# The first weight product of the dense experts as three fp32r products of high and low parts

## The chip, the core and the metric

The kernel runs on one core of a Trainium2 chip. The core has a matrix engine (TensorE, PE in the profile; its weight loads are listed as PEld), a vector engine (VectorE, DVE), an engine for activation functions (ScalarE, ACT), a general one (GpSimd, POOL), and SyncE (SP), which here only issues DMA transfers. The engines run their own programs and wait for one another through semaphores. The metric is the device time of one execution in microseconds; less is better.

## The reference

Four layers, each a cross attention on a long context and a feed-forward part, are applied to x, 16 sequences of 56 tokens of 128 numbers (896 tokens). The change concerns the feed-forward parts with experts: both inner layers of layer 0 and the one of layer 2. Their core is

```python
def _ffn(h, w1, b1, w2, b2):
    return jax.nn.gelu(h @ w1 + b1, approximate=False) @ w2 + b2
...
out = jnp.zeros_like(h)
for e in range(E):                       # E = 8 experts, w1[e] 128x512, w2[e] 512x128
    out = out + _ffn(h, w1[e], b1[e], w2[e], b2[e]) * cw[..., e:e + 1]
```

Layer 0 weighs each token's two best experts by a softmax (its second inner layer chooses by sequence), and all other weights cw are zero. Layer 2 has no biases, and each expert takes a fixed number of tokens by their score. Everything is in float32.

## The kernel before

The kernel computes all eight experts for all 896 tokens and lets the zero weights drop what isn't chosen. `stage_experts` does that and is called three times: twice from `layer0_ffn`, once from `layer2_ffn`. All stages run one after the other; each is a block in which the five engines run their programs, and the next block begins when all have ended.

Within the stage the tokens lie transposed in `ht` (128 features x 896 tokens; the trace calls it sb_zt). Weights are double buffered: `w1s[j]` and `w2s[j]`, where j is the expert's number modulo 2 (the trace calls all of them sb_w).

- TensorE: `up(e)` multiplies the first weight by the tokens, in four blocks f of 128 hidden units; each block fills one of two pairs of PSUM banks, in two products of 448 columns (L1820). `down(e)` multiplies the activations by the second weight, 8 token tiles x 4 blocks (L1830). The program is up(0), and then in step e: up(e+1), down(e). So behind down(e-1) comes up(e+1), and behind that down(e).
- ScalarE: in step e four Gelus (L1872), each from a pair of PSUM banks into `g`. TensorE may refill a pair when its Gelu is done (`gelu_done`).
- VectorE: before the loop, in stages with biases, it copies the transposed combine weights (L1881) and adds a product of them with the second bias (L1884), for which up(0) waits. In step e, in layer 0 only, it takes statistics of context rows for a later stage (`context_stats`, L1894 and L1898); then it waits for down(e) and adds the eight tiles of the result to the sum, each times its weight (L1907, "the combine").
- SyncE: loads the first two experts' weights before the loop (L1787, L1788). In step e it waits until up(e) has read its weight, then loads the first weight of expert e+2 (L1797); waits for down(e), then loads the second (L1799); in layer 0, it also loads context rows for the statistics (L1803). After step 7 it issues `early` loads of later stages (L1808) and waits until they have landed.

Within each engine everything runs in the order of its program.

Of the kernel before, what the change touches and what calls it, by code (L numbers as in the profile page):

```python
# [17 lines left out]
F32 = mybir.dt.float32  # L18
F32R = mybir.dt.float32r
U32 = mybir.dt.uint32  # L20
ALU = mybir.AluOpType
ACT = mybir.ActivationFunctionType
X = mybir.AxisListType.X

B, S, D, SK = 16, 56, 128, 1500
H = 16
PAIRS, TP = B // 2, 2 * S
TOK = B * S
HALF = TOK // 2
HQ = H * S  # L30
KT = 125
E, DFF = 8, 512
# [4 lines left out]
DMA = 16  # L37
# [51 lines left out]
def halves(psum_two_banks):  # L89

    return psum_two_banks[:, :, 0:HALF]


def two(ap):

    return ap.rearrange("p (a c) -> p a c", a=2)
# [1655 lines left out]
def stage_experts(c, ht, acc, cw, w1, w2, b1=None, b2=None, early=(), stats_of=None):  # L1752

    nc, d, sg = c.nc, c.dram, c.stage("experts")
    ps = c.ps
    F = DFF // 128
    with ExitStack() as st:
        sb = alloc(c, st)
        w1s = [sb(f"w1_{j}", [D, DFF]) for j in range(2)]
        w2s = [sb(f"w2_{j}", [128, F, D]) for j in range(2)]  # L1760
        g = sb("g", [128, 2, F, TOK])
        if b1 is not None:
            b1s = sb("b1", [128, E, F])
# [13 lines left out]
        with nc.Block() as block:  # L1777
            @block.sync
            def _(sp):
                c.clear_old(sp)  # L1780

                def before():
                    if b1 is not None:
                        sp.dma_start(b1s[:], b1).then_inc(sg["biases"], DMA)
                        sp.dma_start(b2s[:], b2).then_inc(sg["biases"], DMA)
                    for j in range(2):
                        sp.dma_start(w1s[j][:], w1[:, j, :]).then_inc(sg[f"w1_{j}"], DMA)  # L1787
                        sp.dma_start(w2s[j][:], w2[:, j, :, :]).then_inc(sg[f"w2_{j}"], DMA)  # L1788
                    if stats_of is not None:
                        for e in range(2):  # L1790
                            sp.dma_start(context[e][:], d["ctx"][stats_of + e].rearrange("(t p) d -> p t d", p=KT)).then_inc(
                                sg[f"context_{e}"], DMA)

                def step(i, j, two_more, one_more):
                    if two_more:
                        sp.wait_ge(sg["up_full"], i * 8 + 4 * (j + 1))
                        sp.dma_start(w1s[j][:], w1[:, i * 2 + (j + 2), :]).then_inc(sg[f"w1_{j}"], DMA)  # L1797
                        sp.wait_ge(sg["down_full"], i * 2 + (j + 3))
                        sp.dma_start(w2s[j][:], w2[:, i * 2 + (j + 2), :, :]).then_inc(sg[f"w2_{j}"], DMA)  # L1799
                        if stats_of is not None:  # L1800
                            e = i * 2 + j
                            sp.wait_ge(sg["stats"], e + 1)
                            sp.dma_start(context[j][:], d["ctx"][stats_of + e + 2].rearrange(  # L1803
                                "(t p) d -> p t d", p=KT)).then_inc(sg[f"context_{j}"], DMA)

                emit(sp, before, step)
                for into, of in early:
                    sp.dma_start(into, of).then_inc(sg["early_loaded"], DMA)  # L1808
                if early:
                    sp.wait_ge(sg["early_loaded"], len(early) * DMA)  # L1810

            @block.tensor
            def _(pe):
                def up(i, j):
                    pe.wait_ge(sg[f"w1_{j}"], i * DMA + DMA)
                    for f in range(F):
                        bank = UP + 2 * (f % 2)
                        pe.wait_ge(sg["gelu_done"], i * 8 + (4 * j + f + 1))
                        for a in range(2):
                            last = pe.matmul(ps[:, bank + a, 0:HALF], w1s[j][:, f * 128:(f + 1) * 128],  # L1820
                                             ht[:, a * HALF:(a + 1) * HALF], start=True, stop=True)
                        last.then_inc(sg["up_full"], 1)

                def down(i, j):
                    pe.wait_ge(sg[f"w2_{j}"], i * DMA + DMA)
                    pe.wait_ge(sg["combined"], i * 2 + (j + 1))
                    pe.wait_ge(sg["gelu_done"], i * 8 + (4 * (j + 1) + 2))
                    for t in range(PAIRS):
                        for f in range(F):
                            last = pe.matmul(ps[0:TP, DOWN + 2 * j + t // 4, (t % 4) * D:(t % 4 + 1) * D],  # L1830
                                             g[:, j, f, t * TP:(t + 1) * TP], w2s[j][:, f, :],
                                             start=(f == 0), stop=(f == F - 1))
                    last.then_inc(sg["down_full"], 1)

                def before():
                    pe.sem_inc(sg["gelu_done"], 2)
                    pe.sem_inc(sg["combined"], 2)
                    pe.sem_inc(sg["down_full"], 2)
                    if b1 is not None:
                        for t in range(PAIRS):  # L1840
                            last = pe.transpose(ps[0:E, t // 4, (t % 4) * TP:(t % 4 + 1) * TP], cw[:, :, t],
                                                c.ident[0:TP, 0:TP])
                        last.then_inc(sg["cw_turned"], 1)
                        pe.wait_ge(sg["cw_t_ready"], 1)
                        pe.wait_ge(sg["biases"], 2 * DMA)
                        for t in range(PAIRS):
                            last = pe.matmul(ps[0:TP, 2 + t // 4, (t % 4) * D:(t % 4 + 1) * D], cw_t[:, t, :], b2s[:],
                                             start=True, stop=True)
                        last.then_inc(sg["b2_product"], 1)
                        pe.wait_ge(sg["b2_added"], 1)  # L1850
                    up(0, 0)

                def step(i, j, two_more, one_more):
                    if one_more:
                        up(i + j, 1 - j)
                    down(i, j)

                emit(pe, before, step)

            @block.scalar  # L1860
            def _(act):
                def before():
                    if b1 is not None:
                        act.wait_ge(sg["biases"], 2 * DMA)

                def step(i, j, two_more, one_more):
                    act.wait_ge(sg["down_full"], i * 2 + (j + 1))
                    for f in range(F):
                        act.wait_ge(sg["up_full"], i * 8 + (4 * j + f + 1))
                        src = halves(ps[:, UP + 2 * (f % 2):UP + 2 * (f % 2) + 2, :])  # L1870
                        bias = b1s[:, i * 2 + j, f:f + 1] if b1 is not None else 0.0
                        act.activation(two(g[:, j, f, :]), src, ACT.Gelu, bias=bias).then_inc(sg["gelu_done"], 1)  # L1872

                emit(act, before, step)

            @block.vector
            def _(dve):
                def before():
                    if b1 is not None:
                        dve.wait_ge(sg["cw_turned"], 1)  # L1880
                        dve.tensor_copy(cw_t[:].rearrange("e (a t) q -> e a (t q)", a=2), ps[0:E, 0:2, 0:HALF]).then_inc(  # L1881
                            sg["cw_t_ready"], 1)
                        dve.wait_ge(sg["b2_product"], 1)
                        dve.tensor_tensor(acc[:].rearrange("p (a t) d -> p a (t d)", a=2),  # L1884
                                          acc[:].rearrange("p (a t) d -> p a (t d)", a=2), ps[0:TP, 2:4, :],
                                          ALU.add).then_inc(sg["b2_added"], 1)
                        dve.wait_ge(sg["b2_added"], 1)
# [11 lines left out]
                    last.then_inc(sg["aggregated"], 1)  # L1899

                def step(i, j, two_more, one_more):
                    if stats_of is not None:
                        context_stats(i * 2 + j)
                    dve.wait_ge(sg["down_full"], i * 2 + (j + 3))
                    dve.wait_ge(sg["combined"], i * 2 + (j + 2))
                    for t in range(PAIRS):
                        last = dve.scalar_tensor_tensor(  # L1907
                            acc[:, t, :], ps[0:TP, DOWN + 2 * j + t // 4, (t % 4) * D:(t % 4 + 1) * D],
                            cw[:, i * 2 + j, t:t + 1], acc[:, t, :], ALU.mult, ALU.add)
                    last.then_inc(sg["combined"], 1)  # L1910
# [711 lines left out]
```

## Time and profile before

| | us |
|---|---|
| time of the kernel before, three runs | 3385.85, 3393.82, 3396.22 |
| its median | 3393.82 |
| the profiled execution, its own time | 3379.74 |
| span of that execution in the profile | 3377.9 |
| TensorE busy over the span | 2837.0 (84%) |
| VectorE busy | 2198.2 (65%) |
| ScalarE busy | 1728.2 (51%) |
| GpSimd busy | 1135.3 (34%) |
| all products of L1820 (up), busy | 155.1 |
| all products of L1830 (down), busy | 171.1 |

The span is what the profile covers, from the first to the last instruction; the time of the execution is 1.8 us longer. Busy time of TensorE counts a product from its start to a modelled end, so products that follow one another closely overlap, and the distance of two starts says what one costs. The idle time that the profile puts in front of an instruction names the instruction that ended it, the releaser. PEclk is the clock that TensorE was granted, 1.00 for 2.4 GHz and 0.50 for 1.2 GHz.

### The profile page before, as it was taken

Reading aid. Unit: us, or ns where it says so; the run is one execution under the profiler, and the core shown is the slowest. Engines: PE = TensorE matmul, PEld = TensorE weight load, DVE = VectorE, ACT = ScalarE, POOL = GpSimd, SP = SyncE. Lnnn points to the kernel's source line nnn. Section 1 sums busy time; section 2 is a strip of 40 time slices with the busy share of each in tenths; the row PEclk is TensorE's granted clock in tenths of the full one; section 3 lists DMA queues with packets and bytes.
Section 4 is the critical chain, followed back from the end, with each engine's and each line's share of the span. In section 5 each row is a group of like instructions: output and inputs, shape, how many; then the busy total and the mean of one; then the engine's idle time right before and its main releaser. Section 6 shows DMA issues by size and latency. Waiting matters only on the chain. (4 is left out here: it accounts for less than half of the span.)

```text
span 3377.9 us, 51485 instructions
## 1 busy us (share of the span) xinstructions
PE 2837.0 (84%) x17143; PEld 2274.4 (67%) x17143; DVE 2198.2 (65%) x5915; ACT 1728.2 (51%) x3702; POOL 1135.3 (34%) x743
## 2 busy tenths in 40 slices
PE   4888888588786959999999995497999999998377
PEld 2454455266655738999999994375888888887276
DVE  3666666353353458888888873416888888886765
ACT  1444444132132228778888862223777677764047
POOL 1576767210030012111111100003676666663052
PEclk6999999678876979999999997697999999999678
DMA  4434341002101341011011000134211111110075
GB/s 103 118 95 113 94 111 33 6 2 76 53 1 45 106 132 34 24 32 32 17 32 32 22 1 18 41 108 152 64 56 64 50 56 60 59 50 18 0 204 153
DMA packets 158550, 208.08 MB, mean 62 GB/s; under 512 B 24971, under 2 KB 126260, under 8 KB 157788
## 3 DMA queue, kind: packets, MB, share of 16 engines
q1 hardware_dynamic: 150108, 175.43, 18.7%
q0 software_dynamic: 8192, 29.48, 3.2%
q8 instruction: 138, 2.26, 0.3%
q14 instruction: 112, 0.92, 0.1%
HBM read 146.43 MB, written 16.06 MB: 48 GB/s over the span
## 5 line engine op out<-in xcount | busy, mean ns | idle before, releaser
L720 POOL TENSOR_TENSOR sb_p_a<-sb_side_rows,sb_mask_rows 112x500 f32<-112x500 f32 x384 | 505.9, 1360 | 633.5 <-DMA sb_mask_rows<-mask 447.1
L753 DVE TENSOR_TENSOR sb_pt_lo<-ps,sb_pt_hi 125x448 fp32r<-125x448 f32 x800 | 495.9, 620 | 242.7 <-ACT sb_pt_hi L659 241.3
L659 ACT ACTIVATE sb_pt_hi<-ps 125x448 fp32r<-125x448 f32 x800 | 433.7, 542 | 280.6 <-PE ps L518 278.8
L506 PE MATMUL ps<-sb_ct_hi,sb_q_hi 128*112 128x500 f32 (+2 forms) x896 | 382.0, 426 | 21.8 <-DVE sb_part_max L767 15.1
L1218 POOL TENSOR_TENSOR sb_p_sum<-sb_p_sum,sb_p 125x896 f32<-125x896 f32 x160 | 335.4, 2097 | 67.4 <-ACT sb_p L1162 54.3
L1242 DVE TENSOR_REDUCE sb_part_max<-ps 112x1 f32<-112x500 f32 x384 | 244.8, 674 | 156.3 <-PE ps L1082 154.9
L700 POOL TENSOR_TENSOR sb_rows_in<-sb_rows_in,sb_gb 125x512 f32<-125x512 f32 x48 | 62.0, 1291 | 802.9 <-ACT sb_rows_in L650 802.9
L508 PE MATMUL ps<-sb_ct_lo,sb_q_hi 128*112 128x500 f32 (+2 forms) x896 | 325.6, 363 | 0.0
L507 PE MATMUL ps<-sb_ct_hi,sb_q_lo 128*112 128x500 f32 (+2 forms) x896 | 325.5, 363 | 0.0
L1162 ACT ACTIVATE sb_p<-ps 125x896 f32<-125x896 f32 x192 | 176.1, 918 | 242.2 <-PE ps L1057 237.1
L535 PE MATMUL ps<-sb_pt_hi,sb_cn_hi 125*128 125x448 f32 x800 | 296.8, 371 | 0.3 <-DVE sb_pt_lo L753 0.3
L665 ACT ACTIVATE sb_p_a<-sb_p_a,sb_less_max 112x500 f32<-112x500 f32 x384 | 271.4, 707 | 49.4 <-DVE sb_less_max L772 49.4
L536 PE MATMUL ps<-sb_pt_hi,sb_cn_lo 125*128 125x448 f32 x800 | 292.4, 365 | 0.0
L537 PE MATMUL ps<-sb_pt_lo,sb_cn_hi 125*128 125x448 f32 x800 | 292.3, 365 | 0.0
L665 ACT ACTIVATE sb_p<-sb_p,sb_less_max 112x500 f32<-112x500 f32 (+1 forms) x384 | 277.5, 723 | 20.9 <-DVE sb_less_max L772 20.9
L767 DVE CUSTOM_DVE_ANT_0 sb_p<-ps,sb_zeros 112x390 f32<-112x390 f32 (+1 forms) x512 | 276.0, 554 | 1.7 <-PE ps L508 1.7
L518 PEld LDWEIGHTS ps<-sb_ident,sb_p_a 112*125 112x125 f32 x1536 | 221.8, 189 | 63.9 <-issue 39.9
L518 PEld LDWEIGHTS ps<-sb_ident,sb_p 112*125 112x125 f32 x1664 | 239.3, 188 | 28.7 <-ACT sb_p L665 8.4
L767 DVE CUSTOM_DVE_ANT_0 sb_p_a<-ps,sb_p_a 112x500 f32<-112x500 f32 x384 | 256.0, 667 | 3.3 <-PE ps L508 3.2
L518 PE MATMUL ps<-sb_ident,sb_p_a 112*125 112x112 f32 x1536 | 229.0, 271 | 27.3 <-DVE sb_pt_lo L753 23.8
L518 PE MATMUL ps<-sb_ident,sb_p 112*125 112x112 f32 x1664 | 245.1, 269 | 1.9 <-ACT sb_p L665 1.4
L1082 PE MATMUL ps<-sb_keys,sb_queries 96*112 96x500 f32 x384 | 162.7, 487 | 39.4 <-DVE sb_part_max L1242 33.5
(337 smaller groups left out, 5608.8 us busy)
## 6 DMA issues: line engine op xcount, KB each, us to landing
sb_keys<-sb_k_high SPq DMA_DIRECT2D x128, 187.5 KB, 3.9
sb_q_lo<-qk SPq DMA_DIRECT2D x32, 448.0 KB, 3.3
sb_w<-f_w SPq DMA_DIRECT2D x48, 256.0 KB, 3.7
sb_ct<-ctxT SPq DMA_DIRECT2D x16, 750.0 KB
sb_keys<-sb_k_low SPq DMA_DIRECT2D x64, 187.5 KB, 4.0
sb_context<-ctx SPq DMA_DIRECT2D x16, 750.0 KB
sb_rows_in<-ctx SPq DMA_DIRECT2D x16, 750.0 KB
sb_raw<-ctxT SPq DMA_DIRECT2D x16, 750.0 KB, 4.2
```

What stands on the lines that cost most here:

```text
L506: pe.matmul(out, q_hi[j][:, rows], ct_hi[j][:, k0:k0 + kn], start=True, stop=False)
L507: pe.matmul(out, q_lo[j][:, rows], ct_hi[j][:, k0:k0 + kn], start=False, stop=False)
L508: pe.matmul(out, q_hi[j][:, rows], ct_lo[j][:, k0:k0 + kn], start=False, stop=True).then_inc(sg["scored"], 1)
L518: last = pe.transpose(ps[0:KT, TURN_BANK + s % 2, r * TP:(r + 1) * TP], p[slot_of(g, r)][:, k * KT:(k + 1) * KT], c.ident[0:TP, 0:TP])
L535: pe.matmul(out, cn_hi[j][:, k, :], pt_hi[b][:], start=(k == 0), stop=False)
L536: pe.matmul(out, cn_lo[j][:, k, :], pt_hi[b][:], start=False, stop=False)
L659: act.activation(pt_hi[b][:], ps[0:KT, TURN_BANK + s % 2, 0:QW], ACT.Copy).then_inc(sg["pt_high"], 1)
L665: act.activation(p[u][:, k0:k1], p[u][:, k0:k1], ACT.Exp, bias=less_max[:, u:u + 1], accum_out=part_sum[:, g % 2, r, j:j + 1]).then_inc(sg ...
L720: pool.tensor_tensor(p[slot_of(g, r)][:, k0:k1], side_rows[:, hp, k0:k1], mask_rows[:, k0:k1], ALU.add).then_inc(sg["biased"], 1)
L753: dve.tensor_tensor(pt_lo[b][:], ps[0:KT, TURN_BANK + s % 2, 0:QW], pt_hi[b][:].bitcast(F32), ALU.subtract).then_inc(sg["pt_low"], 1)
L767: dve.tensor_tensor_reduce(p[u][:, k0:k0 + kn], ps[0:TP, SCORE_BANK + q % SCORE_BANKS, 0:kn], added, scale, -3.0e38, ALU.add, ALU.max, par ...
L1218: pool.tensor_tensor(total[:], first[:], p[s % P_BUFS][:], ALU.add).then_inc(sg["summed"], 1)
```

## The change

Both factors of the first product are split into a high part in fp32r, a narrower format of 32-bit numbers, and a low part, the rest. ScalarE makes the high part by a copy that rounds (`high`, and one for the tokens), VectorE the low part by a subtraction (`low`, and one for the tokens). TensorE adds up high x high, low x high and high x low in PSUM; low x low is left out. TensorE waits for `w1_low` where it waited for the load of the weight, and SyncE may load the next first weight into a buffer when its low part is made.

```diff
--- before.py
+++ after.py
@@ -1758,6 +1758,10 @@
         sb = alloc(c, st)
         w1s = [sb(f"w1_{j}", [D, DFF]) for j in range(2)]
         w2s = [sb(f"w2_{j}", [128, F, D]) for j in range(2)]
+        w1_hi = [sb(f"w1_hi{j}", [D, DFF], F32R) for j in range(2)]
+        w1_lo = [sb(f"w1_lo{j}", [D, DFF], F32R) for j in range(2)]
+        ht_hi = sb("ht_hi", [D, TOK], F32R)
+        ht_lo = sb("ht_lo", [D, TOK], F32R)
         g = sb("g", [128, 2, F, TOK])
         if b1 is not None:
             b1s = sb("b1", [128, E, F])
@@ -1793,7 +1797,7 @@
 
                 def step(i, j, two_more, one_more):
                     if two_more:
-                        sp.wait_ge(sg["up_full"], i * 8 + 4 * (j + 1))
+                        sp.wait_ge(sg["w1_low"], i * 2 + j + 1)
                         sp.dma_start(w1s[j][:], w1[:, i * 2 + (j + 2), :]).then_inc(sg[f"w1_{j}"], DMA)
                         sp.wait_ge(sg["down_full"], i * 2 + (j + 3))
                         sp.dma_start(w2s[j][:], w2[:, i * 2 + (j + 2), :, :]).then_inc(sg[f"w2_{j}"], DMA)
@@ -1812,13 +1816,16 @@
             @block.tensor
             def _(pe):
                 def up(i, j):
-                    pe.wait_ge(sg[f"w1_{j}"], i * DMA + DMA)
+                    pe.wait_ge(sg["ht_low"], 1)
+                    pe.wait_ge(sg["w1_low"], 2 * i + j + 1)
                     for f in range(F):
                         bank = UP + 2 * (f % 2)
                         pe.wait_ge(sg["gelu_done"], i * 8 + (4 * j + f + 1))
                         for a in range(2):
-                            last = pe.matmul(ps[:, bank + a, 0:HALF], w1s[j][:, f * 128:(f + 1) * 128],
-                                             ht[:, a * HALF:(a + 1) * HALF], start=True, stop=True)
+                            out, rows, cols = ps[:, bank + a, 0:HALF], slice(f * 128, (f + 1) * 128), slice(a * HALF, (a + 1) * HALF)
+                            pe.matmul(out, w1_hi[j][:, rows], ht_hi[:, cols], start=True, stop=False)
+                            pe.matmul(out, w1_lo[j][:, rows], ht_hi[:, cols], start=False, stop=False)
+                            last = pe.matmul(out, w1_hi[j][:, rows], ht_lo[:, cols], start=False, stop=True)
                         last.then_inc(sg["up_full"], 1)
 
                 def down(i, j):
@@ -1859,7 +1866,16 @@
 
             @block.scalar
             def _(act):
+                def high(e):
+
+                    act.wait_ge(sg[f"w1_{e % 2}"], (e // 2 + 1) * DMA)
+                    if e >= 2:
+                        act.wait_ge(sg["up_full"], F * (e - 1))
+                    act.activation(w1_hi[e % 2][:], w1s[e % 2][:], ACT.Copy).then_inc(sg["w1_high"], 1)
+
                 def before():
+                    act.activation(ht_hi[:], ht[:], ACT.Copy).then_inc(sg["ht_high"], 1)
+                    high(0)
                     if b1 is not None:
                         act.wait_ge(sg["biases"], 2 * DMA)
 
@@ -1870,12 +1886,23 @@
                         src = halves(ps[:, UP + 2 * (f % 2):UP + 2 * (f % 2) + 2, :])
                         bias = b1s[:, i * 2 + j, f:f + 1] if b1 is not None else 0.0
                         act.activation(two(g[:, j, f, :]), src, ACT.Gelu, bias=bias).then_inc(sg["gelu_done"], 1)
+                    if one_more:
+                        high(2 * i + j + 1)
 
                 emit(act, before, step)
 
             @block.vector
             def _(dve):
+                def low(e):
+
+                    dve.wait_ge(sg["w1_high"], e + 1)
+                    dve.tensor_tensor(w1_lo[e % 2][:], w1s[e % 2][:], w1_hi[e % 2][:].bitcast(F32),
+                                      ALU.subtract).then_inc(sg["w1_low"], 1)
+
                 def before():
+                    dve.wait_ge(sg["ht_high"], 1)
+                    dve.tensor_tensor(ht_lo[:], ht[:], ht_hi[:].bitcast(F32), ALU.subtract).then_inc(sg["ht_low"], 1)
+                    low(0)
                     if b1 is not None:
                         dve.wait_ge(sg["cw_turned"], 1)
                         dve.tensor_copy(cw_t[:].rearrange("e (a t) q -> e a (t q)", a=2), ps[0:E, 0:2, 0:HALF]).then_inc(
@@ -1899,6 +1926,8 @@
                     last.then_inc(sg["aggregated"], 1)
 
                 def step(i, j, two_more, one_more):
+                    if one_more:
+                        low(2 * i + j + 1)
                     if stats_of is not None:
                         context_stats(i * 2 + j)
                     dve.wait_ge(sg["down_full"], i * 2 + (j + 3))
```

How the change stands in the programs of the engines: VectorE, first expert stage, from its beginning. Before (sb_cw_t is the copy of the combine weights, L1907 the combine):

```order
L1881 COPY sb_cw_t<-ps 8x896
L1884 TENSOR_TENSOR sb_r<-sb_r,ps 112x1024
L1894 BN_STATS sb_stats<-sb_context 125x6 x12
L1898 BN_AGGR sb_context_mv<-sb_stats 125x2 x12
L1907 SCALAR_TENSOR_TENSOR sb_r<-ps,sb_cw,sb_r 112x128 x8
```

And after, in the same place (L1899 is `low`, L1936 the combine, w_0 and w_1 the two buffers):

```order
L1904 TENSOR_TENSOR sb_ht_lo<-sb_zt,sb_ht_hi 128x896
L1899 TENSOR_TENSOR sb_w_lo<-sb_w_0,sb_w_hi 128x512
L1908 COPY sb_cw_t<-ps 8x896
L1911 TENSOR_TENSOR sb_r<-sb_r,ps 112x1024
L1899 TENSOR_TENSOR sb_w_lo<-sb_w_1,sb_w_hi 128x512
L1921 BN_STATS sb_stats<-sb_context 125x6 x12
L1925 BN_AGGR sb_context_mv<-sb_stats 125x2 x12
L1936 SCALAR_TENSOR_TENSOR sb_r<-ps,sb_cw,sb_r 112x128 x8
L1899 TENSOR_TENSOR sb_w_lo<-sb_w_0,sb_w_hi 128x512
```

Two subtractions have come in ahead of the copy of the combine weights; then each step begins with the subtraction for the next expert, so that the one for expert 2 (the last row) stands behind the combine of expert 0.

ScalarE, the same stage, a piece of the difference (L1877 is the high part of the tokens, L1874 `high`, L1888 the Gelu):

```order
-L1872 ACT_TABLE_LOAD
-L1872 ACTIVATE sb_g<-ps,sb_b 128x896 x32
-L1777 UNCONDITIONAL_BRANCH
+L1867 UNCONDITIONAL_BRANCH
+L1877 ACTIVATE sb_ht_hi<-sb_zt 128x896
+L1874 ACTIVATE sb_w_hi<-sb_w_0 128x512
+L1888 ACT_TABLE_LOAD
+L1888 ACTIVATE sb_g<-ps,sb_b 128x896 x4
+L1874 ACTIVATE sb_w_hi<-sb_w_1 128x512
```

The 32 Gelus, which followed one another, now come in fours, and behind each four stands the high part for the next expert.

TensorE, the same stage, before (sb_zt with sb_w is up, sb_w with sb_g is down; the two buffers tell even experts from odd ones):

```order
L1820 MATMUL ps<-sb_zt,sb_w_0 128x448 x8
L1820 MATMUL ps<-sb_zt,sb_w_1 128x448 x8
L1830 MATMUL ps<-sb_w_0,sb_g 112x128 x32
L1820 MATMUL ps<-sb_zt,sb_w_0 128x448 x8
L1830 MATMUL ps<-sb_w_1,sb_g 112x128 x32
```

And the added rows around down(0), of the difference:

```order
+L1826 MATMUL ps<-sb_ht_hi,sb_w_hi 128x448
+L1827 MATMUL ps<-sb_ht_hi,sb_w_lo 128x448
+L1828 MATMUL ps<-sb_ht_lo,sb_w_hi 128x448
+L1837 MATMUL ps<-sb_w_0,sb_g 112x128 x32
+L1826 MATMUL ps<-sb_ht_hi,sb_w_hi 128x448
```

The order of ups and downs is the old one; each product of 448 columns has become three.

## Rows read from the trace of the kernel before

**Rows 1.** Windows view: length, busy us (instructions) of PE PEld DVE ACT POOL, PEclk, DMA share, GB/s
```profile
809.87:895.03 85.16, 85.16 (x546) 66.99 (x544) 37.71 (x224) 24.18 (x24) 0.00 (x0) 1.00 0.30 89
```

**Rows 2.** Timeline, one expert: start, duration, engine, line, out<-in, count [idle before <-releaser]
```profile
809.87 6.18 PE L1820 MATMUL ps<-sb_zt,sb_w 128*128 128x448 f32 x16
...
811.63 1.01 ACT L1872 ACTIVATE sb_g<-ps,sb_b 128x896 f32<-128x896 f32 x1 [7.54 <-PE ps L1820]
...
815.88 7.15 PE L1830 MATMUL ps<-sb_w,sb_g 128*112 128x128 f32 x64
...
822.87 6.18 PE L1820 MATMUL ps<-sb_zt,sb_w 128*128 128x448 f32 x16
...
823.07 2.16 DVE L1907 SCALAR_TENSOR_TENSOR sb_r<-ps,sb_cw,sb_r 112x128 f32<-112x128 f32 x8 [7.58 <-PE ps L1830]
...
825.15 2.40 DVE L1894 BATCH_NORM_STATS2 sb_stats<-sb_context 125x6 f32<-125x128 f32 x12
```

**Rows 3.** Timeline, TensorE in row attention: an fp32r trio of 448 columns
```profile
1700.00 0.37 PE L535 MATMUL ps<-sb_pt_hi,sb_cn_hi 125*128 125x448 f32 x1
...
1700.41 0.36 PE L537 MATMUL ps<-sb_pt_lo,sb_cn_hi 125*128 125x448 f32 x1
1700.61 0.59 PE L518 MATMUL ps<-sb_ident,sb_p 112*125 112x112 f32 x4
```

**Rows 4.** Timeline, the start of the first expert stage
```profile
780.65 0.35 SPq L1787 DMA_DIRECT2D sb_w<-f_w  x1
...
781.74 1.08 DVE L1881 COPY sb_cw_t<-ps 8x896 f32<-8x896 f32 x1 [2.46 <-PE ps L1841]
...
787.94 5.21 PE L1820 MATMUL ps<-sb_zt,sb_w 128*128 128x448 f32 x8 [1.31 <-DVE sb_r L1884]
...
791.40 1.28 ACT L1872 ACT_TABLE_LOAD   x1 [16.39 <-PE ps L1820]
...
802.88 7.15 PE L1830 MATMUL ps<-sb_w,sb_g 128*112 128x128 f32 x64
```

**Rows 5.** Groups by line and shape: count | busy us, mean ns | idle before
```profile
L1994 DVE TENSOR_TENSOR sb_t<-sb_t,sb_w 128x512 f32<-128x512 f32 x2 | 1.4, 692 | 0.1
...
L740 DVE TENSOR_TENSOR sb_ct_lo<-sb_raw,sb_ct_hi 128x500 fp32r<-128x500 f32 x48 | 50.9, 1064 | 2.2 <-ACT sb_ct_hi L630 2.2
...
L644 ACT ACTIVATE sb_cn_hi<-sb_raw 125x512 fp32r<-125x512 f32 x48 | 29.9, 622 | 1.5 <-DMA sb_raw<-ctx 1.5
```

**Rows 6.** Line view, first stage: landing of the loads of L1787, then of L1797
```profile
DMA to landing us min/median/max: 3.0/3.7/4.4
...
DMA to landing us min/median/max: 5.5/11.0/11.3
```

**Rows 7.** Timeline, the third expert stage: its first up, and its end
```profile
2165.29 15.04 PE L1820 MATMUL ps<-sb_zt,sb_w 128*128 128x448 f32 x32 [4.23 <-DMA sb_w<-f_w]
...
2252.74 4.08 SPq L1808 DMA_DIRECT2D sb_side_rows<-side_rows  x8
...
2272.36 2.16 DVE L1907 SCALAR_TENSOR_TENSOR sb_x<-ps,sb_cw,sb_x 112x128 f32<-112x128 f32 x8 [4.83 <-PE ps L1830]
...
2285.97 1.64 DVE L150 BATCH_NORM_STATS2 sb_stats<-sb_x 112x6 f32<-112x128 f32 x8 [11.45 <-PEq L1777]
```

**Rows 8.** Windows view, as in rows 1: three pauses of TensorE, each with what follows
```profile
1244.68:1247.69 3.01, 0.00 (x0) 0.03 (x1) 2.87 (x5) 1.69 (x4) 0.00 (x0) 1.00 1.09 368
1247.69:1251.69 4.00, 4.00 (x23) 3.86 (x24) 3.17 (x12) 0.00 (x0) 0.00 (x0) 1.00 0.48 147
2342.24:2344.90 2.66, 0.01 (x2) 0.01 (x1) 1.44 (x4) 2.10 (x5) 2.66 (x3) 1.00 0.13 47
2344.97:2348.97 4.00, 3.87 (x8) 2.08 (x9) 3.71 (x8) 3.14 (x8) 4.00 (x4) 0.50 0.09 12
3297.10:3299.18 2.08, 0.01 (x1) 0.00 (x0) 1.80 (x9) 1.32 (x5) 1.47 (x3) 1.00 1.04 265
3300.84:3304.04 3.20, 3.20 (x17) 3.20 (x16) 3.20 (x31) 3.14 (x12) 1.89 (x3) 0.50 1.05 265
```

## The prediction, made before the run

> **What bounds the kernel now.** I first asked the page for the busy shares, then cut out the stretches of the three expert stages, because the edit touches nothing else. In the first of them, from the third up on, the windows view shows TensorE busy all the time (85.16 of 85.16 us) at a granted clock of 1.00, with VectorE at 38 us, ScalarE at 24 us and GpSimd at nothing [rows 1]. TensorE sets the time there, so a shorter TensorE program is worth its full amount as long as TensorE does not start to wait. The timeline of one expert comes next [rows 2]: the first weight product ("up") of expert e+1 starts at 809.87, the second ("down") of expert e at 815.88, the next up at 822.87, so up takes 6.01 us, down 6.99 us, an expert 13.00 us. VectorE folds a down into the result (the "combine", L1907) from 823.07, 0.20 us after TensorE has gone on to the next up, and is free at 825.15. In the kernel before nobody waits for the combine at that point: TensorE is already in the next up. That is the place to watch.
>
> **Part 1, the products: a gain.** One fp32 product of 448 columns takes two records; 16 records per up make 6.01 / 16 = 0.376 us a record, 0.75 us a product. The change issues 24 fp32r products per up. Row attention has fp32r products of the same 448 columns, a trio back to back from 1700.00, its third at 1700.41, the next instruction at 1700.61 [rows 3]: 0.61 / 3 = about 0.205 us each, so 24 x 0.205 = 4.92 us. The two PSUM bank pairs add a little: a pair is full after 6 x 0.205 = 1.23 us, its Gelu starts 0.26 us later (811.63 against 809.87 + 4 x 0.376) and takes 1.01 [rows 2], so with 0.1 us to restart TensorE the third pair cannot start before 2.60, against 2.46 by its own pace. Up becomes about 5.1 us and saves 0.9 us (0.6 if the trio is slowed by other traffic, 1.2 if it reaches a quarter of the fp32 cost, 24 x 0.188 = 4.5 us).
> The Trainium skill ("FP8 and Floating Point Precision", TensorE Precision Notes) says that a true fp32 product is four passes through the array, so that three single-pass products would cost three quarters: up 4.5 us by that rule. The row stands nearer to 4.9, and I go by the row.
> The first up of a stage is slower: from 787.94 to 802.88 lie two ups, so it takes 14.94 - 6.01 = 8.93 us, in part at half clock and with a load of the Gelu table (791.40) [rows 4]. A quarter of that would be 2.2, a warm up saves 0.9; I take 1.5.
>
> **Part 2, the wait in the steady loop: the loss.** Up(e+1) now waits for the low part of its weights. On VectorE that subtraction stands first in step e, and so behind the combine of step e-1, as the order of VectorE shows; and the combine waits for down(e-1). On TensorE up(e+1) comes directly behind down(e-1). So TensorE, done with down(e-1), has to wait until VectorE has run the combine and then the subtraction, with down(e) queued behind the wait and nothing else to do. By [rows 2] VectorE is free 825.15 - 822.87 = 2.28 us after TensorE could have gone on. The subtraction of 128x512 between SBUF tiles is not in the stage; nearest is L1994, 128x512, 0.69 us [rows 5]. L740, 128x500, has a mean of 1.06, but in a stage where GpSimd is busy at the same time (its column in [rows 8] at 2342.24), which it is not here [rows 1, 5]. With 0.1 us to restart TensorE the stall is 2.28 + 0.69 + 0.1 = about 3.1 us. ScalarE's high part (0.62, L644) is made while down(e-1) still runs and costs nothing on the path; neither do the context statistics, which stand behind the subtraction and run beside up and down. The next load of the first weight takes up to 11.3 us to land [rows 6], still before the ScalarE copy that needs it holds anyone up, since a round is now 15 us. SyncE issues it when the low part of expert e is made, which is before up(e); what is queued behind that wait, the second weight and the context rows, goes on waiting for down(e) as before.
> The stall stands ahead of up(2) to up(7). Up(1) has another one: its high part follows the four Gelus of expert 0 on ScalarE, so after up(0) comes 0.26 + 1.01 (last Gelu) + 0.62 (high) + 0.69 (low) + two handovers = 2.7 us.
>
> **Part 3, the start of a stage.** The subtraction for expert 0 stands ahead of the copy of the combine weights (L1881, at 781.74) on VectorE [rows 4]. Its weight is issued at 780.65 and lands 3.0 us later (the quicker of the two loads of that line) [rows 4, 6], then 0.62 + 0.69 and handovers: 785.1 instead of 781.74, and the chain to up(0) moves by 3.3 us. That holds for the two stages with biases. The third waits for the weight already (2165.29 [rows 7]): +1.5 us.
>
> **Part 4, the end of the third stage.** Its last combine starts at 2272.36, but the next stage at 2285.97, because SyncE waits for big early loads that it issues at 2252.74, after down(5) [rows 7]. What happens behind down(5), one up and one stall, is hidden there.
>
> **The sum without the clock.** Ups: 7 + 7 + 6 at -0.9 = -18; first ups 3 x -1.5 = -4.5; stalls 6 + 6 + 5 = 17 at +3.1 = +52.7; ahead of up(1) 3 x +2.7 = +8.1; starts 2 x 3.3 + 1.5 = +8.1. Together +46 us.
>
> **The clock.** TensorE now pauses about 3 us in every round. What such a pause does is seen elsewhere in this trace. Five pauses of 2 to 3.6 us begin at full clock. After the one ending at 1247.69 the granted clock stays at 1.00; after those ending at 2344.90 and 3299.18 it is 0.50 (1.2 GHz) [rows 8], and so it is after the two others. Four in five fell; I take 7 in 10, since the one that didn't is, at 3.01 us with dense work on both sides, the most like these. The shortest fall lasted 3.20 us [rows 8]; at half speed 1.6 us are lost, 1.5 with some of it in the pause. 20 pauses that count x 0.7 x 1.5 = +21 us. If the clock stays low longer, 2.5 us each: +50; if it never falls: 0.
> The Trainium skill ("TensorE: Matmul & The Clock Gate", Why this matters for your kernels) speaks against this change on the same ground: it warns against idle gaps between bursts of matmuls, since the engine then falls back to half rate. By that rule nearly every pause would cost something (20 x 1.5 = 30 us instead of 21), by the rows here most, not all.
>
> **Total.** 46 + 21 = +67 us. Made against the profiled execution (3379.74, span 3377.9) that is 3447; that execution is 14 us below the median of the three runs, 3393.82. Against the median, which I forecast: 3461 us, 2.0% slower.
>
> **The rivals.**
> A. Stalls as above, but the clock holds, as after 1247.69 [rows 8]: 3393.8 + 46 = 3440. Against it: four falls in five.
> B. The clock falls at every pause and stays low through most of the next up: 46 + 50 = +96, 3490. For it: after 2344.90 it was still low four us later [rows 8]; against it: TensorE waited again there, while here it has 12 us of dense work after each pause.
> C. Not slower: the subtraction gets ahead of the combine, that is, it ends before down(e-1) does. Then the 17 stalls go and with them the falls: 46 - 53 = -7, 3387, within 0.3% (10 us, about what a measurement of this kernel can tell from no change). It decides at 3 us: that is the lead that VectorE would need. Against it is only the order of VectorE's program, and it is fixed.
> D. Faster: C, and up at 4.5 us (20 x -0.3 = -6) and the starts hidden (-8): 3373.
> E. The change doesn't do what it says: the fp32r products run no faster than fp32, 24 x 0.75 = 18 us an up, +12 x 20 = 240 more. The fp32r rows of 0.205 us speak against it [rows 3].
>
> **How the numbers follow.** The forecast 0.62, A 0.2, B 0.1, C 0.04, D 0.02, E 0.02. Slower by over 0.3%: 0.94; within 0.3%: 0.04; faster: 0.02. The range takes in A with its ups at 4.5 us (3440 - 6) and, below, the profiled base (14 us lower, 3426); above, B and its rounding: 3426 to 3494.
>
> **What would show it.** In the profile of the changed kernel: TensorE idle about 3 us ahead of each up of experts 2 to 7, released by the VectorE subtraction, which starts as the combine ends; up about 5.1 us; down unchanged at 7; expert period 15 us at full clock; granted clock 0.50 for some 3 us after most pauses; the third stage longer by a few us less than the others. The forecast is wrong if TensorE is released by ScalarE or a DMA instead, if the subtraction takes well over 0.7 us, or if the clock holds.

## The result, and the profile after

| | median us | runs | ratio to before |
|---|---|---|---|
| before | 3395.02 | 3385.85 to 3403.13 (4) | |
| after | 3462.25 | 3454.69 to 3471.83 (4) | 1.0191 [1.0169, 1.0214] |

The change makes the kernel 67 us slower; forecast were 3461 us and +67. The profiled execution took 3471.83 us (span 3470.0), the longest of the four, while the one of before, 3379.74, was shorter than all its runs. So the two spans, 92 us apart, don't compare as they stand. The difference has to be taken from the stages that the edit touches. Windows view of the kernel after, the three expert stages, each from TensorE's first matmul (in the third, the two that turn the routing weights just ahead of it) to the first instruction of the norm behind it (L150; columns as in rows 1):

```profile
790.27:933.09 142.82, 114.43 (x728) 105.43 (x728) 51.40 (x267) 38.79 (x43) 0.00 (x0) 0.88 0.24 73
1093.83:1236.97 143.14, 112.88 (x728) 104.16 (x729) 52.64 (x269) 38.78 (x43) 0.00 (x0) 0.88 0.31 88
2217.84:2363.88 146.04, 107.71 (x706) 100.50 (x707) 23.60 (x75) 35.82 (x43) 0.00 (x0) 0.87 0.30 81
```

The same stretches of the kernel before:

```profile
780.05:897.55 117.50, 111.89 (x664) 85.16 (x664) 45.49 (x258) 33.44 (x34) 0.00 (x0) 0.95 0.30 89
1060.37:1179.68 119.31, 111.68 (x665) 85.18 (x665) 46.73 (x260) 33.45 (x34) 0.00 (x0) 0.94 0.38 105
2160.43:2285.97 125.54, 107.66 (x642) 81.66 (x643) 17.55 (x65) 30.66 (x34) 0.00 (x0) 0.92 0.34 94
```

They grew by 25.3, 23.8 and 20.5 us, 69.7 together, and PEclk fell from between 0.92 and 0.95 to 0.87 and 0.88. The other 22 us of the spans' difference lie where no line changed: 10 us ahead of the first expert stage, 14 us behind the third. In the profiles of the experiments, with the same code there, the first expert stage begins between 784 and 800 us, and what follows the third takes 1093 to 1102 us (before 1092, after 1106), so most of these 22 us are the spread between executions. From here on the sum of the three stages (before: 362.4 us, after: 432.0) is what I compare.

One expert of the kernel after, timeline (as rows 2; L1837 is down, L1936 the combine, L1899 the subtraction, L1826 the first product of a trio):

```profile
818.07 7.15 PE L1837 MATMUL ps<-sb_w,sb_g 128*112 128x128 f32 x64
...
819.18 0.62 ACT L1874 ACTIVATE sb_w_hi<-sb_w 128x512 fp32r<-128x512 f32 x1
...
825.26 2.16 DVE L1936 SCALAR_TENSOR_TENSOR sb_r<-ps,sb_cw,sb_r 112x128 f32<-112x128 f32 x8 [10.68 <-PE ps L1837]
...
827.33 0.68 DVE L1899 TENSOR_TENSOR sb_w_lo<-sb_w,sb_w_hi 128x512 fp32r<-128x512 f32 x1
827.93 2.41 DVE L1921 BATCH_NORM_STATS2 sb_stats<-sb_context 125x6 f32<-125x128 f32 x12
828.12 0.44 PE L1826 MATMUL ps<-sb_ht_hi,sb_w_hi 128*128 128x448 f32 x1 [2.90 <-issue]
```

Against rows 2: there TensorE went on to the next up 6.99 us after down had begun; here it takes 10.05, 3.06 us more. The high part was ready at 819.8, 7.5 us before the subtraction began. The combine starts when down has ended, the subtraction when the combine has, and TensorE restarts 0.1 us after the subtraction's end at 828.01. Note the releaser: the profile says "issue", so it names nobody for these 2.90 us. The times show who was late.

Two ups of the kernel after, from their first instruction to that of the down behind them, windows view:

```profile
828.12:834.62 6.50, 6.50 (x25) 5.87 (x26) 3.12 (x24) 3.03 (x3) 0.00 (x0) 0.74 0.42 131
844.66:849.81 5.15, 5.15 (x24) 4.48 (x25) 3.13 (x24) 3.03 (x3) 0.00 (x0) 1.00 0.34 102
```

At full clock up takes 5.15 us; where the granted clock falls during it (mean 0.74, so 0.50 for about half of it), 6.5 to 6.65. The clock fell at 16 of the 20 pauses that count: 13 ahead of up(2) to up(7) and the three ahead of up(1); the pause ahead of the third stage's last up is hidden behind the early loads. The Trainium skill ("TensorE: Matmul & The Clock Gate", Why this matters for your kernels) warns against idle gaps between bursts of matmuls, since the clock then falls back to half. The rows agree for these 16 pauses; at the other four, as long as they, the clock held.

### The profile page after: what moved, and what is told of

Its sections match the earlier page's. It is cut to its first block and busy times, and to the rows that moved or that the text cites. A ratio compares the mean times of both kernels' runs of the same rounds, so it can differ in the third digit from the quotient of the medians.

```text
span 3470.0 us, 51955 instructions
## 1 busy us (share of the span) xinstructions
PE 2849.3 (82%) x17335; PEld 2337.0 (67%) x17335; DVE 2217.7 (64%) x5942; ACT 1745.5 (50%) x3729; POOL 1134.9 (33%) x743
## 5 line engine op out<-in xcount | busy, mean ns | idle before, releaser
L518 PE MATMUL ps<-sb_ident,sb_p_a 112*125 112x112 f32 x1536 | 229.4, 272 | 27.4 <-DVE sb_pt_lo L753 23.9
```

The costliest lines, as they stand in the source:

```text
L518: last = pe.transpose(ps[0:KT, TURN_BANK + s % 2, r * TP:(r + 1) * TP], p[slot_of(g, r)][:, k * KT:(k + 1) * KT], c.ident[0:TP, 0:TP])
```

## The experiments

My theory: the loss is the pause of TensorE, made by the order of VectorE's program, plus the falls of the clock that the pauses bring; the products themselves gain. The rivals: making two halves costs too much wherever it stands; the products gain nothing; the clock is no cause of its own. Each ratio is to the kernel before as it was timed along with that run (medians from 3395 to 3401 us), so two medians of this table don't compare directly. The last column is the sum of the three stages in the one profiled execution.

| kernel | median us | ratio to before | stages, us |
|---|---|---|---|
| before | | 1 | 362.4 |
| after | 3462.25 | 1.0191 [1.0169, 1.0214] | 432.0 |
| e1_low_first | 3402.76 | 0.9989 [0.9969, 1.0009] | 367.4 |
| e2_load_early | 3393.63 | 0.9987 [0.9965, 1.0010] | 363.8 |
| e3_fill | 3438.93 | 1.0099 [1.0075, 1.0123] | 408.1 |
| e4_fp32_wait | 3497.03 | 1.0269 [1.0235, 1.0302] | 468.8 |
| e5_low_mid | 3430.97 | 1.0081 [1.0052, 1.0111] | 402.4 |
| e6_all_early | 3392.11 | 0.9976 [0.9958, 0.9994] | 359.4 |
| e7_early_spread | 3378.79 | 0.9947 [0.9928, 0.9965] | 351.9 |
| e8_before_spread | 3396.17 | 0.9983 [0.9965, 1.0001] | 356.1 |
| e9_load_first | 3362.36 | 0.9897 [0.9868, 0.9926] | 330.4 |

**e1_low_first: the subtraction ahead of the combine.**

```diff
 # VectorE, step
-                    if one_more:
-                        low(2 * i + j + 1)
                     if stats_of is not None:
                         context_stats(i * 2 + j)
+                    if two_more:
+                        low(2 * i + j + 2)
                     dve.wait_ge(sg["down_full"], i * 2 + (j + 3))
 # and low(1) at the end of before()
```

> One edit to the changed kernel: on VectorE the subtraction for expert e+2 stands ahead of the combine of expert e, instead of behind it. My theory (TensorE's pause is the combine plus the subtraction, in VectorE's order): the 3.06 us pause ahead of up(2) to up(7) goes. In the third stage nothing takes its place (expert period 12.1 us). In the first two stages the load of the next first weight, issued behind the context rows and landing after 11 us, becomes the last to arrive: a pause of about 1.5 us is left ahead of up(3) to up(7). Time: 3462 - 53 (stalls) - 20 (falls of the clock) + 15 = about 3405, ratio to before 1.003. Rival 1 (making the two halves is too slow wherever it stands): the pause stays near 3 us, ratio 1.019. Rival 2 (the pause goes, but the products are no faster in this place): ratio 1.008 or more, up at 6 us.

The stages fell by 64.6 us, and with them nearly the whole loss: the same copy and subtraction per expert, in another order, cost almost nothing, so the first rival is out. Up took 5.1 to 5.2 us, so the second is out too. In the third stage the pause is gone and the expert period is 11.98 us, timeline:

```profile
2213.61 0.45 PE L1826 MATMUL ps<-sb_ht_hi,sb_w_hi 128*128 128x448 f32 x1
...
2218.69 7.15 PE L1837 MATMUL ps<-sb_w,sb_g 128*112 128x128 f32 x64
2225.59 0.45 PE L1826 MATMUL ps<-sb_ht_hi,sb_w_hi 128*128 128x448 f32 x1
```

In the first two a smaller pause is left ahead of seven of the twelve ups from up(2) on, of 0.2 to 1.9 us, some 8 us in all where I had expected 15. So the ratio I had forecast, 1.003, was too high and lies outside the interval. What is late there, timeline of e1:

```profile
842.68 0.63 ACT L1874 ACTIVATE sb_w_hi<-sb_w 128x512 fp32r<-128x512 f32 x1 [5.38 <-DMA sb_w<-f_w]
...
843.34 0.69 DVE L1899 TENSOR_TENSOR sb_w_lo<-sb_w,sb_w_hi 128x512 fp32r<-128x512 f32 x1 [6.71 <-ACT sb_w_hi L1874]
...
844.14 0.44 PE L1826 MATMUL ps<-sb_ht_hi,sb_w_hi 128*128 128x448 f32 x1 [0.89 <-issue]
```

ScalarE waits for the load of the weight, VectorE for ScalarE, TensorE for VectorE.

**e2_load_early: that load one expert earlier.**

```diff
 # SyncE, before(): after the context rows, w1 of expert 2 once low(0) is made; step:
-                        sp.wait_ge(sg["w1_low"], i * 2 + j + 1)
-                        sp.dma_start(w1s[j][:], w1[:, i * 2 + (j + 2), :]).then_inc(sg[f"w1_{j}"], DMA)
+                    e = i * 2 + j
+                    if e + 3 < E:
+                        sp.wait_ge(sg["w1_low"], e + 2)
+                        sp.dma_start(w1s[1 - j][:], w1[:, e + 3, :]).then_inc(sg[f"w1_{1 - j}"], DMA)
```

> The kernel of e1_low_first, and SyncE issues the load of the first weight one expert earlier, ahead of the context rows. My theory: the pause of 1.5 us that e1_low_first leaves in the first two stages was the load, and goes too; left are the pause ahead of up(1) and the later start of each stage. Expert period 12.1 us in all three stages, granted clock 1.00 from up(2) on. Time 3462 - 53 - 20 = about 3390, ratio 0.998 to 1.000. Rival (the pause that is left is something else than the load, for example ScalarE): ratio as in e1_low_first.

The pauses ahead of up(2) to up(7) are gone in all stages, and the first two are 4.2 and 3.4 us shorter than with e1. The third is 4.0 us longer: its end waits for the early loads, which took 35 us from the first issue to the last landing here and 33 with e1, and its up(0) and up(1) took 1.2 us more, since the clock fell at up(1) here and not with e1. The sum of the stages can move by a few us for such reasons alone. The two ratios don't tell e1 and e2 apart.

**e3_fill: the pause filled.**

```diff
 # TensorE, up
+                    e = 2 * i + j
+                    if e:
+                        pe.wait_ge(sg["combined"], e)
+                        for n in range(3 if e == 1 else 4):
+                            pe.matmul(ps[:, DOWN + 2 * ((e - 1) % 2), 0:HALF], c.ident[:], ht[:, 0:HALF],
+                                      start=True, stop=True)
                     pe.wait_ge(sg["ht_low"], 1)
                     pe.wait_ge(sg["w1_low"], 2 * i + j + 1)
```

> The changed kernel, but TensorE does not wait idle: ahead of each up from expert 1 on it makes three or four more fp32 products of 448 columns (about 3 us) into PSUM banks that the next down overwrites; their result is used nowhere. All waits stay. My theory (a fall of the granted clock costs about 1.45 us beside the pause, at 16 of the 20 pauses that count): the clock stays at 1.00 through the loop, each up takes 5.15 us, and the time falls by 16 x 1.45 = 23 us to about 3439, ratio 1.013. Rival 1 (the falls cost nothing of their own, since something else holds up): ratio stays 1.019. Rival 2 (the fill delays the start of up by more than it saves): ratio over 1.019.

The wait is as long as it was (15.2 us from down to down, as with the pauses that kept the clock), but no up behind a fill was slow: all 21 took 5.1 to 5.2 us. One of them, windows view:

```profile
823.68:828.85 5.17, 5.17 (x25) 4.50 (x25) 3.14 (x24) 3.02 (x3) 0.00 (x0) 1.00 0.32 97
```

The stages fell by 23.9 us, forecast 23: so much of the loss was the clock, and the remaining 46 us are pauses and late starts less the gain of the products. The ratio fell by 0.009 against the changed kernel, 31 us with some 11 to either side, which holds these 23.9; the 1.013 that I had forecast for it lies just above its interval.

**e4_fp32_wait: all the waits, fp32 products.**

```diff
 # SyncE, step: the load of the next first weight also waits until up(e) has read this one
+                        sp.wait_ge(sg["up_full"], i * 8 + 4 * (j + 1))
 # TensorE, up
-                            pe.matmul(out, w1_hi[j][:, rows], ht_hi[:, cols], start=True, stop=False)
-                            pe.matmul(out, w1_lo[j][:, rows], ht_hi[:, cols], start=False, stop=False)
-                            last = pe.matmul(out, w1_hi[j][:, rows], ht_lo[:, cols], start=False, stop=True)
+                            last = pe.matmul(out, w1s[j][:, rows], ht[:, cols], start=True, stop=True)
```

> The changed kernel with the products of before: up is one fp32 product per block and half of the tokens, on the unsplit weight and tokens; the high and low parts are still made, and TensorE still waits for the low part. So it has the whole loss and no gain. My theory: up returns to 6.0 us at full clock, the pauses stay at 3.06 us and so do the falls. Time 3462 + 18 (20 ups at 0.9) + 4 (first ups) = about 3484, ratio 1.026. Rival (the three products are what made the kernel slower, and the waits are harmless): ratio about 1.00.

The direction is right, so the products do gain; the size of the profiled execution isn't: its stages grew by 36.8 us, not 22. The ratio, 1.0269, is as forecast; it is 27 us above that of the changed kernel with some 14 to either side, so it can't tell the two sizes apart. At full clock up took 6.1 us as I said, but it was at full clock in only 3 of 21 ups. In 13 it took 7.6 to 7.8 us and in five 9.1, windows view of one of each:

```profile
844.60:853.76 9.16, 9.16 (x17) 4.38 (x17) 3.13 (x24) 3.02 (x3) 0.00 (x0) 0.66 0.37 114
826.77:834.56 7.79, 7.79 (x17) 3.76 (x18) 3.13 (x24) 3.02 (x3) 0.00 (x0) 0.78 0.41 128
```

The pauses are the same ones (10.04 us from down to up), so the later load held nobody up; a fall costs an up of fp32 products 1.7 or 3.0 us, one of fp32r products 1.45.

**e5_low_mid: a shorter pause.**

```diff
 # VectorE: low(1) at the end of before(), none at the start of a step; in the combine
                             cw[:, i * 2 + j, t:t + 1], acc[:, t, :], ALU.mult, ALU.add)
+                        if t == 3 and two_more:
+                            low(2 * i + j + 2)
                     last.then_inc(sg["combined"], 1)
```

> One edit to the changed kernel: VectorE makes the subtraction for the next expert in the middle of the combine, behind four of its eight tiles. My theory (the pause is what VectorE does between the end of down and the end of the subtraction): the pause ahead of up(2) to up(7) shrinks by four tiles, 1.05 us, from 3.06 to 2.0 us, 17 x 1.05 = 18 us, and with the shorter pause the granted clock falls less often (about 7 times instead of 16, another 13 us). Time about 31 us below the changed kernel, ratio to before 1.010. Rival (a fall depends on whether TensorE pauses at all, not on how long): as many falls as before, ratio 1.014.

Timeline of one pause:

```profile
823.24 1.13 DVE L1935 SCALAR_TENSOR_TENSOR sb_r<-ps,sb_cw,sb_r 112x128 f32<-112x128 f32 x4 [10.69 <-PE ps L1837]
...
824.28 0.68 DVE L1899 TENSOR_TENSOR sb_w_lo<-sb_w,sb_w_hi 128x512 fp32r<-128x512 f32 x1
824.88 1.12 DVE L1935 SCALAR_TENSOR_TENSOR sb_r<-ps,sb_cw,sb_r 112x128 f32<-112x128 f32 x4
825.06 0.44 PE L1826 MATMUL ps<-sb_ht_hi,sb_w_hi 128*128 128x448 f32 x1 [1.86 <-issue]
```

TensorE now waits for four tiles of the combine and not for the other four. From down to up it is 9.01 us, a pause of 2.02. Ahead of up(2) to up(7) the clock fell at 6 of 18 pauses (13 of 18 with 3.06 us, none of the seven of 0.2 to 1.9 us in e1). The stages fell by 29.6 us, forecast 31. The rival, as many falls as with the longer pause, had the ratio at 1.014; the interval ends at 1.0111, so it is out.

**e6_all_early, e7_early_spread, e8_before_spread, e9_load_first: towards a faster kernel.** First, ScalarE's high part ahead of the Gelus and the combine weights first at a stage's start:

```diff
 # ScalarE, step
+                    if one_more:
+                        high(2 * i + j + 1)
                     act.wait_ge(sg["down_full"], i * 2 + (j + 1))
                     for f in range(F):
 ...
-                    if one_more:
-                        high(2 * i + j + 1)
 # VectorE, before(): cw_t copied first, then ht_lo, low(0), the sum with the bias, low(1)
```

> The kernel of e2_load_early, and ScalarE makes the high part for the next expert ahead of its four Gelus instead of behind them, and at the start of a stage VectorE copies the combine weights before it splits the tokens and the first weight. My theory: the pause of 2.6 us ahead of up(1) goes in all three stages, with the falls of the clock that follow it, and the later start (3.0 us) goes in the first two. The three stages together take 7 + 3 + 6 = 16 us less than with e2_load_early (363.9 us by its profile): about 348 us against 362 before, ratio 0.996. Rival (ScalarE's copy ahead of the Gelus delays them, and up with them): ups longer than 5.15 us, ratio 0.999 or more.

The pause ahead of up(1) became a longer one within it, in the first two stages, timeline:

```profile
814.16 0.63 ACT L1878 ACTIVATE sb_w_hi<-sb_w 128x512 fp32r<-128x512 f32 x1 [6.08 <-DMA sb_w<-f_w]
814.69 1.89 ACT L1894 ACTIVATE sb_g<-ps,sb_b 128x896 f32<-128x896 f32 x2
...
815.74 0.74 PE L1830 MATMUL ps<-sb_ht_hi,sb_w_hi 128*128 128x448 f32 x1 [6.07 <-ACT sb_g L1894]
```

ScalarE's copy for expert 2 now stands ahead of expert 1's Gelus and waits for its load, issued behind 1.5 MB of context rows; the Gelus wait behind it, and TensorE for a bank. It is the pattern of the change again, on another engine: a short step in front of work that others wait for, itself waiting. Only the third stage, with no context rows, came out as meant (126.5 to 120.6 us), and the three together took 359.4 us where I had forecast 348.

```diff
 # e7 (on e6) and e8 (on the kernel before): SyncE, step, behind the load of w2; the loop after the last step goes
+                        for into, of in early[2 * e:2 * e + 2]:
+                            sp.dma_start(into, of).then_inc(sg["early_loaded"], DMA)
 # e9, on e7: before(): w1 of expert 2 ahead of the context rows, and in the step
-                        for into, of in early[2 * e:2 * e + 2]:
+                        for into, of in (early[2 * e:2 * e + 2] if stats_of is None else early[max(e - 2, 0):max(e - 1, 0)]):
```

> The kernel of e6_all_early, and SyncE issues the early loads for later stages two per expert from expert 0 on, instead of all behind the last expert's loads. My theory: in the second and third stage the end is set by these loads, not by TensorE (some 15 us between the last combine and the next stage in the third, some 4 us in the second), so that what the products gain at the end is hidden there; spread out, they no longer set it. Stages together about 329 us, ratio 0.990. Rival (the loads then hold up the weights of the experts, which share the DMA engines): pauses ahead of up or down, ratio 0.996 or more.

> The kernel before, with the early loads spread as in e7_early_spread and nothing else, to tell what the spreading is worth by itself. My theory: the third stage ends some 11.5 us earlier, the second 1 to 2 us: ratio 0.996. So e7_early_spread against this is what the split products are worth once nothing hides them, about 0.6%. Rival (the loads delay the experts' weights): ratio 1.000 or more.

The third stage did as forecast: 120.6 to 108.2 us in e7, and 125.5 to 114.7 in e8. The second stage lost 5.1 and 4.6 us, for two large loads per expert came in front of an expert's weight. That is the named rival, in one stage of two. With this, and with the wait within up(1) that e6 had left in two stages, e7's stages took 351.9 us where I had forecast 329; and e8 isn't clear of no change (0.9983 where 0.996 was forecast).

> The kernel of e7_early_spread with two edits to SyncE's order. At the start of a stage the load of expert 2's first weight is issued ahead of the two loads of context rows, not behind them; and in the second stage the early loads go one per expert from expert 2 on, not two from expert 0 on. My theory: in e6 and e7 ScalarE waits 6 us for that load in the first two stages, with its copy standing ahead of expert 1's Gelus, and so does TensorE; and 4 us are lost in the second stage when the early loads hold up the next weight. Both go: the first stage about 110 us, the second about 113, the third 108 as before, together 331 against 352 with e7 and 362 with the kernel before; ratio 0.990. Rival (the pause is ScalarE's place, not the load): stages as in e7, ratio 0.995.

The stages took 109.9, 112.5 and 108.0 us, 330.4 together; expert period 12.08 us. Windows view of e9, from the first up to the end of the last down, first and third stage:

```profile
797.51:897.00 99.49, 98.72 (x704) 92.49 (x704) 45.19 (x255) 37.08 (x39) 0.00 (x0) 0.98 0.31 92
2162.84:2261.48 98.64, 97.98 (x704) 92.47 (x704) 19.51 (x63) 34.74 (x40) 0.00 (x0) 0.98 0.41 109
```

TensorE is busy again nearly all the time (98.72 of 99.49 us), much as in rows 1, and the expert takes 0.92 us less than the 13.00 of rows 2: the gain of Part 1 as it was worked out. At 0.9897 [0.9868, 0.9926] this kernel beats both. Of the 32 us of the stages, the third stage's spread loads are worth 10.8 by e8. The other 21 are near what the rows of the products give (21 ups at 0.92 and three first ups at 1.2, 23 us), but no run has the fp32 products with e9's order of loads, so that this share is the products' is argued, not shown.

## Why the prediction was right, point by point

- **The total.** The interval of the ratio spans 57 to 73 us, and the stages grew by 69.7, so that 67 us came out within 1 us of the forecast is luck; the terms below are what held.
- **The products.** Up at full clock 5.15 us (5.1 forecast). The trio kept the pace of rows 3: 0.205 us a product, not the 0.188 of a quarter of the fp32 cost. The sum by the Trainium skill's four passes ("FP8 and Floating Point Precision", TensorE Precision Notes), 4.5 us an up, was too low here. The first up took 7.6 us, a gain of 1.3 (1.5 forecast).
- **The pause.** 3.06 us ahead of up(2) to up(7) (3.1), 2.63 ahead of up(1) (2.7), the subtraction 0.68 (0.69 from L1994). e1 showed its cause by taking the order away, e5 its size by halving the combine ahead of it.
- **The start.** The copy of the combine weights came 3.03 us later (3.3), the third stage's first up 1.8 (1.5).
- **The end of the third stage.** It grew by less than the others, as said: 20.5 against 25.3 and 23.8.
- **The clock.** 16 of 20 pauses (14 forecast), 1.45 us each (1.5): 23 us, and 23.9 by e3, against 21. The mechanism held; the share of falls was taken a little low. The count behind it was one short: from 600 us on, the trace of the kernel before has six such pauses that begin at full clock, and the clock fell at five.
- **Rivals.** A (the clock holds) is out by the granted clock and by e3, and B by the 1.45 us of a fall where it needed 2.5. C (no pause) is what e1 made of the kernel: the stages end 5 us above those of before, where 7 us below were worked out. Of these 12 us 8 are the loads in the first two stages, which rival C left out and which became the next to be late, and 3 are falls of the clock at two of the pauses ahead of up(1), which it left out as well. D, which needed C, is out with it for this kernel. E is out by up's 5.15 us.
- **What missed.** I named the VectorE subtraction as the releaser that the profile would show; the rows say "issue" for all the pauses but those ahead of up(1) and one at a start. And of my expectations for the experiments, e1's ratio, e4's size in the profile, e6 and the second stage in e7 and e8 were wrong: in e1 the loads were less late than I had taken them, for e4 I had not priced the slower clock, for the rest a load behind other loads.

## What to carry to other kernels

An edit that gives a busy engine less work can still lose if it adds a wait: ask what stands in front of the awaited instruction in its own engine's program, and whether that work depends on the engine that will wait. Here a subtraction of 0.7 us cost 3 us at a time because it stood behind work that could only start when TensorE had ended the product before; ahead of that work in the same program, it held nobody up. Then ask which load becomes the last to arrive, since in this case it was the next limit three times.

## What was not expected

Where the clock fell, a pause of TensorE cost about half as much again (1.45 us for 3.06), and how often it fell went with the length of the pause: 13 of 18 at 3.06 us, 6 of 18 at 2.02, one execution each. The shorter pause also makes a shorter round, and no run sets the two apart. The same pauses cost the fp32 products of e4 twice as much as the fp32r ones at times (9.1 us instead of 6.1, the clock at 0.66 on average); why the clock stayed low longer there was not tried.
